# Value products of two steps in one block, output copies on ScalarE, the ranking spread over two groups

## The edit

Value products of steps s-2 and s-1 run together, after the third score product of every even step. `probs` has three buffers instead of two, and to make room two of the five tiles of `ring` (the experts' rows) lie where other buffers end their life, and are loaded once group 8's value products are done. ScalarE makes the output copies, between its exponentials. The pairs of maximum products have fixed places, four in two steps; `turn_maxima` comes after the fourth score product of step 14. VectorE ranks the groups of experts in one attention group and the experts in the next, and GpSimd does a part of it.

```diff
-    AHEAD = 5
-    SLOTS = (1, 2, 5, 8)
-    PASS = (1, 104)
-    TURN_AT = 111
-    NEXT_PASS = (111, 20)
+    AHEAD = 4
+    PLACES = ((0, 3), (1, 0), (1, 3))
+    PROBS = 3
...
+        def pair_at(s, r):
+            if s % 2 == 0 and r == 2:
+                return 2 * s
+            for i, (odd, at) in enumerate(PLACES):
+                if (s % 2, r) == (odd, at):
+                    return 2 * (s - odd) + 1 + i
+            return None
...
             sp.wait_ge(scattered, 16 * (E + NT * TOPK))
-            for d in range(XGR):
+            for d in range(XGR - 2):
                 load_rows(d)
             negmax(FFN_AT + 1)
+            sp.wait_ge(pv_done, STEPS * FFN_AT + STEPS + PV0)
+            for d in range(XGR - 2, XGR):
+                load_rows(d)
             store_results(FFN_AT)
...
+            def output(n, qb):
+                act.wait_ge(pv_done, STEPS * n + KT * (qb + 1) + PV0)
+                if n > 0:
+                    act.wait_ge(o_stored, 16 * 2 * REP * n)
+                act.activation(O_sb[:, qb, :], banks[7], ACT.Copy).then_inc(o_done, 1)
...
                         if r == 0:
-                            act.wait_ge(pv_done, STEPS * n + s - 1 + PV0)
+                            act.wait_ge(pv_done, STEPS * n + s + 1 - PROBS + PV0)
                         act.wait_ge(st_done, UNITS * n + u + 1)
-                        act.activation(probs[s % 2][:, r, :], ...
+                        act.activation(probs[(STEPS * n + s) % PROBS][:, r, :], ...
+                    if s == KT:
+                        output(n, 0)
+                    elif s == 0 and n > 0 and n != FFN_AT + 1:
+                        output(n - 1, 1)
...
+            def beside(n, s, r):
+                at = pair_at(s, r)
+                if at is None:
+                    return
+                if at < PAIRS - AHEAD:
+                    if n + 1 < NGRP:
+                        max_pair(n + 1, AHEAD + at)
+                elif n + 2 < NGRP:
...
+                    max_pair(n + 2, at - PAIRS + AHEAD)
...
+                        if s == STEPS - 2 and r == 3 and n + 1 < NGRP:
+                            turn_maxima(n + 1)
                         beside(n, s, r)
-                        if r == 2:
+                        if r == 2 and s % 2 == 0:
                             if s > 0:
+                                values(n, s - 2)
                                 values(n, s - 1)
                             elif n > 0 and n != FFN_AT + 1:
+                                values(n - 1, STEPS - 2)
                                 values(n - 1, STEPS - 1)
```

More of the change, by code:

```diff
@@ L111, in build_layer @@
         tile_col = sb("tile_col", [P, 2], I32)
-        ring = sb("ring", [P, XGR, 2, RW], F32)
+        ring = [sb(f"ring{s}", [P, 2, RW], F32) for s in range(XGR - 2)]
         sa = ExitStack()
@@ L147, in build_layer @@
         rt.close()
+        c_lo, c_hi = choice[:, :, :, 0:PG:2], choice[:, :, :, 1:PG:2]
+        pair_max = work[0][:, :, 0:2 * EG].rearrange("p t (g e) -> p t g e", g=EG)
+        pair_min = work[1][:, :, 0:2 * EG].rearrange("p t (g e) -> p t g e", g=EG)
+        first, second, third = small[:, 0, :, :], small[:, 1, :, :], small[:, 2, :, :]
+        more = work[0][:, :, :].rearrange("p t (g e) -> p t g e", g=EG)
+        same = work[1][:, :, :].rearrange("p t (g e) -> p t g e", g=EG)
+        halved = work[2][:, :, 0:2 * EG].rearrange("p t (g e) -> p t g e", g=EG)
+        other = gsc[:, :, :].unsqueeze(2).broadcast_to([P, NT, EG, EG])
+        own = gsc[:, :, :].unsqueeze(3).broadcast_to([P, NT, EG, EG])
+        rank, keep, drop = small[:, 0, :, :], small[:, 1, :, :], small[:, 2, :, :]
+        masked = both[:, 1, :, :]
         sw = ExitStack()
@@ L177, in build_layer @@
         bb = ExitStack()
-        probs = [sb(f"probs{p}", [P, REP, BANK], F32, bb) for p in range(2)]
+        probs = [sb(f"probs{p}", [P, REP, BANK], F32, bb) for p in range(PROBS)]
         QS[FFN_AT % RING] = sb(f"QS{FFN_AT % RING}", [P, REP, SEQ], BF16, bb)
@@ L194, in build_layer @@
         h_lo = [sb(f"h_lo{p}", [P, 2 * P], F32R) for p in range(2)]
+        ring += [sb(f"ring{s}", [P, 2, RW], F32) for s in range(XGR - 2, XGR)]
+        sb("up_to_QS", [P, 16 * P - 4 * RW], F32)
         y_sb = [sb(f"y_sb{p}", [P, 2, D], F32) for p in range(YR)]
@@ L219, in build_layer @@
         pick_step, picks_done, tiles_done = sem("pick_step"), sem("picks_done"), sem("tiles_done")
+        choice_done, ranked, masked_done = sem("choice_done"), sem("ranked"), sem("masked_done")
         tiles_stored = sem("tiles_stored")
@@ L359, in load_rows @@
                     sp.wait_ge(h_done, d - XGR + 1)
-                sp.dma_start(ring[:, d % XGR, :, :], xg_d[d]).then_inc(xg_loaded[d % XGR], 16)
+                sp.dma_start(ring[d % XGR][:, :, :], xg_d[d]).then_inc(xg_loaded[d % XGR], 16)
             def store_rows(d):
@@ L450, in _ @@
                                pattern=[[1, EG], [-1, EG]], channel_multiplier=0).then_inc(consts, 1)
-            pool.memset(ring[:, 0, 0, :], 0.0).then_inc(zero_set, 1)
+            pool.memset(ring[0][:, 0, :], 0.0).then_inc(zero_set, 1)
             pool.memset(XB[:, :, D:RW], 0.0).then_inc(zero_set, 1)
@@ L483, in _ @@
             pool.wait_ge(scores_done, 1)
+            pool.wait_ge(bias_loaded, 16)
             for q in range(2):
                 pool.wait_ge(parts_stored[q], 16 * 3 * NBLK // 2)
+            b4 = bias_sb[:, :].rearrange("p (a g e) -> p a g e", a=1, g=EG).broadcast_to([P, NT, EG, PG])
+            pool.tensor_tensor(choice, scores[:, :, :].rearrange("p t (g e) -> p t g e", g=EG), b4, ALU.add
+                               ).then_inc(choice_done, 1)
             r_(pool.memset(before_p[:, :], 1.0))
@@ L492, in _ @@
             w_split(0)
+            pool.wait_ge(ranked, 2)
+            r_(pool.tensor_tensor(same, same, earlier[:, :, :].unsqueeze(1).broadcast_to([P, NT, EG, EG]), ALU.mult))
+            r_(pool.tensor_tensor(more, more, same, ALU.add))
+            r_(pool.tensor_tensor(halved, more[:, :, :, 0:2], more[:, :, :, 2:4], ALU.add))
+            r_(pool.tensor_tensor(rank, halved[:, :, :, 0], halved[:, :, :, 1], ALU.add))
+            r_(pool.tensor_scalar(keep, rank, 2.0, None, ALU.is_lt))
+            r_(pool.tensor_scalar(drop, keep, -NEG_INF, NEG_INF, ALU.mult, ALU.add))
+            r_(pool.tensor_tensor(choice, choice, keep.unsqueeze(3).broadcast_to([P, NT, EG, PG]), ALU.mult))
+            pool.tensor_tensor(choice, choice, drop.unsqueeze(3).broadcast_to([P, NT, EG, PG]), ALU.add
+                               ).then_inc(masked_done, 1)
             def prefix_e(src, hold):
@@ L611, in _ @@
                 pool.indirect_dma_start(xg[:, :], bass.IndirectOffsetOnAxis(pads[:, e:e + 1], 0),
-                                        ring[:, 0, 0, :], None).then_inc(scattered, 16)
+                                        ring[0][:, 0, :], None).then_inc(scattered, 16)
             pool.wait_ge(tiles_stored, 16)
@@ L736, in exps @@
                         if r == 0:
-                            act.wait_ge(pv_done, STEPS * n + s - 1 + PV0)
+                            act.wait_ge(pv_done, STEPS * n + s + 1 - PROBS + PV0)
                         act.wait_ge(st_done, UNITS * n + u + 1)
-                        act.activation(probs[s % 2][:, r, :], banks[bank_of(u, p, n == NGRP - 1)][:, :], ACT.Exp,
+                        act.activation(probs[(STEPS * n + s) % PROBS][:, r, :], banks[bank_of(u, p, n == NGRP - 1)][:, :], ACT.Exp,
                                        scale=SCALE).then_inc(exp_done, 1)
+                    if s == KT:
+                        output(n, 0)
+                    elif s == 0 and n > 0 and n != FFN_AT + 1:
+                        output(n - 1, 1)
             act.wait_ge(parts_stored[1], 16 * 3 * NBLK // 2)
@@ L744, in _ @@
                 exps(n)
+            output(FFN_AT, 1)
             def hi_of_rows(d):
@@ L780, in _ @@
                 exps(n)
+            output(NGRP - 1, 1)
             def hi_of_attn(n):
@@ L869, in _ @@
                     ln_stats(c + 4)
-            soon = AHEAD + sum(at <= SLOTS[2] for at in places(PASS, PAIRS - AHEAD)) - 1
-            middle = AHEAD + sum(at <= 2 * REP * KT + SLOTS[2] for at in places(PASS, PAIRS - AHEAD)) - 1
+            middle = AHEAD + 2 * KT
             def pick(ins):
@@ L879, in _, with rank_groups @@
             step[0] = 0
[L880 to L900, removed]
+            def rank_groups(v):
+                if v == 8:
+                    dve.wait_ge(choice_done, 1)
                     dve.tensor_tensor(pair_max, c_lo, c_hi, ALU.max)
                     pick(dve.tensor_tensor(pair_min, c_lo, c_hi, ALU.min))
-                elif v == 7:
+                elif v == 10:
                     dve.tensor_tensor(first, pair_max[:, :, :, 0], pair_max[:, :, :, 1], ALU.max)
@@ L906, in rank_experts @@
```

(46 more changed lines are left out.)

## The computation

```python
q, k, v = ...                               # 4 sequences of 1024 tokens, 16 heads, 4 groups
k = jnp.repeat(k, rep, axis=2)              # rep = 4 heads share k and v
scores = jnp.einsum('bqhd,bkhd->bhqk', q, k) * SCALE
weights = jax.nn.softmax(scores, axis=-1)
out = jnp.einsum('bhqk,bkhd->bqhd', weights, v)
...
s_choice = scores + router_bias             # router, per token
group_scores = lax.top_k(sg, 2)[0].sum(-1)  # 4 groups of 4 experts: sum of the two best
_, gidx = lax.top_k(group_scores, 2)        # the two best groups stay
masked = jnp.where(gmask[:, :, None], sg, NEG_INF)
_, topk_idx = lax.top_k(masked, 4)
```

## Where the time went without the edit

| | |
|---|---|
| median of 3 runs | 1110.78 us (1108.76 to 2057.62) |
| profiled execution | 1114.03 us, span 1112.0 us |
| busy, share of the span | PE 95%, DVE 76%, ACT 67%, POOL 47% |
| chain that ended last | PE 72%, DVE 14%, DMA 5%, ACT 4% |
| exponentials, ACT | 1024, 551.2 us, mean 599 ns |
| score products, PE | 1024, mean 385 ns |
| value products, PE | 2048 records, mean 607 ns |
| row maxima, DVE | 512, 603.7 us, mean 1218 ns |
| output copies, DVE | 32, mean 682 ns |

### Its profile

The page is one execution under the profiler, slowest core; times in us unless marked ns, Lnnn a source line. Parts: engine busy times, 40 slices in busy tenths (PEclk is TensorE's granted clock), DMA queues, the critical chain, the costliest instruction groups (busy, mean ns, idle before and its releaser), DMA issues.

```text
span 1112.0 us, 18582 instructions
## 1 busy us (share of the span) xinstructions
PE 1053.8 (95%) x6436; PEld 488.2 (44%) x6436; DVE 846.4 (76%) x1170; ACT 741.9 (67%) x1442; POOL 524.3 (47%) x514
## 2 busy tenths in 40 slices
PE   5998899999999999999999999999999999999996
PEld 4871122222222222222299999995222222222236
DVE  7879998888888888888755555556887888888315
ACT  5860466667777777777766566566777777777870
POOL 1440404903877776768300000003868888877800
PEclk9995799999999999999999999999999999999998
DMA  5637104051432534525056667667594964856306
GB/s 166 178 108 113 58 1 106 2 105 23 84 75 105 151 121 126 155 87 170 9 166 203 205 206 228 195 208 150 76 167 81 168 92 63 123 102 117 50 13 227
DMA packets 137113, 132.92 MB, mean 120 GB/s; under 512 B 32000, under 2 KB 120576, under 8 KB 137024
## 3 DMA queue, kind: packets, MB, share of 16 engines
q1 hardware_dynamic: 110384, 95.36, 33.0%
q0 software_dynamic: 25408, 35.97, 16.7%
q10 hardware_dynamic: 1232, 0.42, 0.1%
HBM read 73.59 MB, written 56.66 MB: 117 GB/s over the span
## 4 chain that ended last, share of the span: by engine, by line
PE 72%; DVE 14%; DMA 5%; ACT 4%; issue 3%; SPq 1%; DVEq 0%; ACTq 0%
PE psum L1160 18%; PE psum L1080 17%; PE psum L1194 17%; PE psum L263 16%; DVE qmax L850 8%; DMA ring<-xg 3%; ACT probs L739 3%; PE psum L1236 2%; PE psum L1256 1%; DMA attn_inv<-inv 1%; DVE stats L806 1%; DVE rest L860 1%; DVE xT_lo L837 1%; DMA XB<-x_in 0%; DMA attn_sum<-O_sb 0%
## 5 line engine op out<-in xcount | busy, mean ns | idle before, releaser
L739 ACT ACTIVATE probs<-psum 128x512 f32<-128x512 f32 x1024 | 551.2, 599 | 191.8 <-PE psum L1194 168.9
L850 DVE TENSOR_REDUCE qmax<-psum 128x1 f32<-128x1024 f32 x512 | 603.7, 1218 | 95.2 <-PE psum L1080 94.2
L1080 PE MATMUL psum<-KS,QS 96*128 96x512 bf16 x1024 | 319.4, 395 | 15.1 <-DVE qmax L850 13.3
L640 POOL DMA_INDIRECT XB<-yg,slots x128 | 198.0, 1547 | 275.2 <-DMA yg<-y_sb 227.5
L1194 PE MATMUL psum<-QS,KS 99*128 99x512 bf16 x1024 | 318.1, 385 | 2.0 <-ACT probs L739 1.2
L1160 PE MATMUL psum<-probs,V 128*32 128x512 f32 x2048 | 274.2, 607 | 4.1 <-ACT probs L739 1.9
L1194 PEld LDWEIGHTS psum<-QS,KS 99*128 99x128 bf16 x1024 | 94.5, 97 | 335.7 <-ACT probs L739 261.7
L1080 PEld LDWEIGHTS psum<-KS,QS 96*128 96x128 bf16 x1024 | 95.4, 99 | 117.8 <-DVE qmax L850 50.7
L626 POOL DMA_INDIRECT xg<-XB,slots x128 | 123.0, 961 | 42.1 <-issue 40.8
L998 DVE TENSOR_TENSOR fx_lo<-psum,fx_hi 128x512 fp32r<-128x512 f32 x72 | 49.7, 691 | 52.9 <-ACT fx_hi L748 52.8
L1160 PEld LDWEIGHTS psum<-probs,V 128*32 128x32 f32 x2048 | 40.6, 108 | 110.8 <-ACT probs L739 104.9
(11 more groups left out here) (204 smaller groups left out, 1075.1 us busy)
## 6 DMA issues: line engine op xcount, KB each, us to landing
ring<-xg SPq DMA_DIRECT2D x72, 260.0 KB, 3.0
yg<-y_sb SPq DMA_DIRECT2D x72, 256.0 KB, 2.1
QS<-q_parts SPq DMA_DIRECT2D x96, 128.0 KB
XB<-x_in SPq DMA_DIRECT2D x16, 512.0 KB, 5.7
attn_num<-O_sb SPq DMA_DIRECT2D x64, 64.0 KB
num_sb<-attn_num SPq DMA_DIRECT2D x8, 512.0 KB, 5.9
out<-XB SPq DMA_DIRECT2D x8, 512.0 KB, 8.1
q_parts<-part SPq DMA_DIRECT2D x8, 384.0 KB, 2.6
```

The lines of the kernel that those rows point to most:

```text
L640: pool.indirect_dma_start(XB[:, t, 0:D], None, yg[:, :], bass.IndirectOffsetOnAxis(slots[:, k, t:t + 1], 0), compute_op=ALU.add).then_inc( ...
L739: act.activation(probs[s % 2][:, r, :], banks[bank_of(u, p, n == NGRP - 1)][:, :], ACT.Exp, scale=SCALE).then_inc(exp_done, 1)
L850: dve.tensor_reduce(qmax[:, v:v + 1], psum[:, at:at + 2 * BANK], AX_X, ALU.max).then_inc(mx_read, 1)
L1080: last = pe.matmul(banks[bank + half], QS[p][0:KROWS, head, P * qt:P * (qt + 1)], KS[p][0:KROWS, BANK * half:BANK * (half + 1)], start=Tru ...
```

## On the chip

The kernel now needs 3.6% more time.

The changed kernel takes 1149.99 us (median of 4 runs, 1148.28 to 1153.3) where the kernel before takes 1111.3: a ratio of 1.036, 95% interval 1.0322 to 1.0398. It is slower by 39 us; 1160 was forecast, with 1120 to 1190 as the range. One execution of the kernel before took 2057.62 us; the ratio leaves it out. The profiled execution has a span of 1146.4 us against 1112.0.

The account below looks back on a forecast made before the run. ScalarE's loop through three score banks was to bound attention: 8 x 6.04 + 1.2 = 49.5 us a group against 46.27. Fifteen groups lose some 49 us, the last 1 us, experts perhaps a few: 1160 us, range 1120 to 1190.

Parts of the forecast that it names:

- The two sides: Attention-group loop of TensorE and ScalarE, 2.84 us a step, no slack: TensorE's side gets shorter, ScalarE's longer.
- ScalarE's round: Attention groups, two steps: 0.84 us to the first value product, values 1.9, fourth score 0.43, five exponentials of 0.573: 6.04 us.
- TensorE's saving: Attention groups: sixteen products, one entry and two steps of values make 5.5 us for two steps instead of 5.67.
- that sum alone: Strongest opposing case, attention groups: TensorE's sum sets the pace, 44 us a group, time 1075 us; faster given 0.20.
- The third buffer of probabilities: Attention groups: the extra buffer was claimed not to help, because the score banks limit the loop; no gain.
- The copies: Two output copies a group, about 0.6 us each, now in ScalarE's loop; on VectorE they were beside it.
- The turning of the maxima: Once a group: the new order hides it, so 0.9 us a group is taken off the loss.
- fifteen groups lose 3.2 us each: Attention groups except the last: each goes from 46.27 to 49.5 us, some 49 us in all.
- The ranking: Router's ranking of experts: moves to where both engines have slack; no gain was given.
- The last group: Final attention group, with seven banks: claimed to lose 1 us.
- The two ring tiles loaded late: Experts' stage: the late loads may cost the experts a few us.

## Afterwards

### Why the prediction was right, and where its size was off

**The main cause.** Two steps of value products in one block keep TensorE from making scores for 1.85 us. Only three score banks exist, so when the last score ahead of the block is made, ScalarE has at most three exponentials left. In one round of the changed kernel that score is made at 452.12 us and ScalarE is done at 453.54; the next score is made at 454.74 and its exponential starts at 455.16, so ScalarE idles 1.62 us in every two steps. No run was made with more score banks in these groups, so that they are the limit is read from these waits. Splitting the block again, with all else of the change left in, brought the kernel from 1149.99 to 1103.86 us and a group from 49.12 to 46.41 us. That this round of ScalarE, from one block to the next, sets the pace was shown by taking one pair of maximum products (0.43 us) out of it: together with halved reductions on VectorE, the round fell from 5.97 to 5.70 us and the kernel from 1131.95 (halved reductions alone, round still 5.97) to 1099.49 us.

**The two sides.** The forecast costed TensorE's own work and ScalarE's round from last exponential to last exponential apart, because before the change both took about 2.84 us a step. That was the step that decided the sign. TensorE's saving is real and small: two steps of values take 1.85 us in one block where they took 2 x 0.99, and one of two entries of 0.10 us is saved. With sixteen other products of 0.216 us its work for two steps is about 3.46 + 0.10 + 1.85 = 5.41 us, an estimate from start-to-start times; the shortest joined round that was measured is 5.70 us. Priced by that sum alone the change would have been a gain of over 30 us, and TensorE's busy share, 47.30 of a steady group's 49.12 us, does not show its waits, because the ends of its products are modelled.

**ScalarE's round** was forecast as 6.04 us and measured 5.97. Its terms came out one by one: from the fifth exponential's end to the first value product 0.81 us (0.84 forecast), the block 1.86 (1.9), the fourth score's way to ScalarE 0.43 (0.43), five exponentials 2.88 (2.87). The third buffer of probabilities was forecast to be no help, since the score banks limit ScalarE. With the value products alone again and that buffer kept, a group took 46.41 us, as before the change: no sign of a gain from it there. In the joined order no run was made without it.

**The copies** were put at 0.6 us each in that round, 1.2 us a group; a round with a copy is only 0.16 us longer (6.13 against 5.97). The copy falls, for the most part, where ScalarE would have waited for the next score anyhow. Putting the copies back on VectorE gained 8 us in the joined order and nothing with the value products alone.

**The turning of the maxima** was forecast to be hidden by the new order and is not: the round with it takes 7.00 us instead of 5.97, once a group, about the 0.9 us that it cost before.

**The step that was mis-sized** is "fifteen groups lose 3.2 us each". The 46.27 us of a steady group was taken for all, but the first three groups, with the ranking on VectorE, took 155.69 us together before, not 139. They now take 152.78: 2.9 us less, where the forecast had 9.6 more. The ranking was said to move to where there is slack and was given no gain. With the value products alone again and the new ranking, these three groups take 145.28 us, 10.4 less than before, so the ranking's move together with the other small parts does pay, and the joined block hides it. Most of the distance from the forecast 49 us to the measured 39 lies here. The steady groups came out near the forecast, 49.12 against 49.5 us, but in part by luck: the rounds were 0.5 us shorter in all and the copies 0.9 us cheaper than forecast, and the turning cost 1.0 us that the forecast had at nothing.

**Smaller terms.** The last group, with seven score banks and no maximum products, was forecast to lose 1 us; from its first bound to the end the kernel took 72.30 instead of 73.92 us. That the joined block costs nothing there fits the three banks as the cause. The two ring tiles loaded late show no cost: the group and the experts together lost 2.1 us, less than a steady group alone. A collision between VectorE and GpSimd, about 7.5 us in the profiled execution and told below, was not forecast. It brought the measured loss nearer to the forecast: without it the two profiled executions would lie some 27 us apart instead of 34.4.

**A rule that did not decide here.** The Trainium skill (Perfetto Trace Analysis, Matmul Optimizations) says that matmuls should be executed back to back in batches, since TensorE scales its power with use. No run here bears that out for these groups: the granted clock is 1.00 in the steady groups both before and after, so the batch had no clock to win.

### What to carry to other kernels

Before joining work on an engine that feeds another, ask how much the other has in its queue: three banks, at 0.54 us of ScalarE's time each, feed it for 1.6 us, so a block of 1.85 us, plus the way in and out of it, starves it. Cost every loop that goes through a limited buffer, not only each engine's sum of work, and after a fix look for the next loop: with one pair of maximum products taken out of ScalarE's round, that pair waited for VectorE, which has only two pairs of banks, and the two-step round stayed at 5.89 us instead of the 5.65 worked out. And before multiplying a steady stage's difference by a count, check that all the stages counted were steady.

### What was not expected of the hardware

In one group after the experts VectorE's small steps before the turning, 0.19 us each in most other groups, took 3.47 and 1.05 us beside GpSimd's elementwise work. The timeline of the changed kernel:

```profile
917.46 0.19 DVE L986 SCALAR_TENSOR_TENSOR mrest<-qmax,mparts 128x32 f32<-128x32 f32 x1
917.68 3.47 DVE L989 TENSOR_TENSOR mparts<-mrest,zero 128x32 bf16<-128x32 f32 x1
...
918.17 2.93 POOL L683 TENSOR_TENSOR attn<-num_sb,inv_sb 128x1024 f32<-128x1024 f32 x1
...
921.16 1.04 POOL L686 CAST attn_hi<-attn 128x1024 fp32r<-128x1024 f32 x1
921.19 1.05 DVE L991 TENSOR_TENSOR mparts<-mrest,mparts 128x32 bf16<-128x32 f32 x1
...
922.30 0.26 PE L1158 MATMUL psum<-ident_bf,mparts 128*96 128x128 bf16 x1 [3.09 <-DVE mparts L991]
```

Both VectorE steps end within 0.06 us of the GpSimd instruction beside them. The Trainium skill (SBUF — State Buffer, Who interferes with whom) says that a VectorE instruction with two SBUF inputs contends with a GpSimd instruction that reads SBUF, and that the ports they share are an exclusive lock; the trace agrees here, with 3.47 us against 0.19. It does not show this of every overlap: at 212.44 to 213.09 us three such steps took 0.19 us each beside a GpSimd TENSOR_SCALAR of 1.49 us.

TensorE's clock fell right behind this wait. Its windows after the idle stretch (from:to, length, PE busy, ..., granted clock, DMA share, GB/s):

```profile
922.50:926.00 3.50, 3.10 (x9) 1.07 (x9) 3.29 (x4) 0.88 (x2) 3.36 (x2) 0.56 0.03 7
926.00:933.00 7.00, 7.00 (x25) 1.52 (x23) 2.96 (x3) 2.86 (x6) 6.40 (x5) 0.50 0.73 119
933.00:940.00 7.00, 6.75 (x40) 2.22 (x37) 4.71 (x4) 4.87 (x10) 5.86 (x4) 0.99 1.14 147
```

From 912 to 922.50 us the granted clock was 1.00. After 3.09 us of idle TensorE was granted half its clock, 1.2 instead of 2.4 GHz, until about 933 us. The group before this turning took 52.41 us and the one after it 53.28 instead of 49.12: 3.3 and 4.2 us. The kernel with the copies on VectorE shows the same collision (3.56 us) and the one with half maxima too (3.15 us). In the kernel before, and with the value products alone, no such step took over 1.7 us; but with the pair moved, in the joined order too, the longest were 2.21 us and, with half maxima as well, 1.30. That the joined order brings it about was not tested: it may be only where the turning falls against GpSimd's work.
